# Cross-attention keys projected channels-first, scores in four 32-row tiles, key norm moved into the exponential

## The chip, the cores and the metric

One core of one Trainium2 chip runs the whole kernel in one launch. The metric is device time in microseconds. The engines named here are TensorE (PE, with its weight loads as PEld), VectorE (DVE), ScalarE (ACT), GpSimd (POOL) and the DMA queue of SyncE (SP).

## The reference

```python
x = x + xattn(layernorm(x), ctx, Wq, Wk, Wv)      # 512 tokens against 8192 context rows, 32 heads of 32
x = x + attn(layernorm(x), Wqkv, Wproj)           # causal, 16 heads of 64
x = x + ffn(layernorm(x), wq_gate, ..., s_down)   # 1024 -> 2816 -> 1024, integer weights with scales

# xattn: context rows m, heads h of 32 channels
q = rmsnorm(heads(x @ Wq.T));  k = rmsnorm(heads(ctx @ Wk.T));  v = heads(ctx @ Wv.T)
attn = softmax(einsum("hnd,hmd->hnm", q, k) * 32 ** -0.5)
out = einsum("hnm,hmd->hnd", attn, v)
```

x is [512, 1024] and the context [8192, 1024], all float32. `rmsnorm` divides each head's 32 channels by the root of their mean square (plus 1e-6). The change touches the first of the three lines only.

## The kernel before, in words

Products that need float32 accuracy from float16 inputs are split: each operand is a float16 high part and a float16 low part, and three products are summed, high·high, high·low, low·high (`SPLIT_TERMS`, `split_product` at L1179, its matmul at L1183).

The cross-attention makes two passes of 16 heads over the context. A pass has 32 chunks (`NCH`) of 256 context rows, so there are 64 **stages**. A stage has 16 **units** u, each one pair of heads against one tile of 128 context rows (2 tiles, `MT`). On PE a unit is (`stage` at L1279):

- the scores of two heads, 2 matmuls of 512 columns (L1292). `kT` holds for each head a stack of 128 rows: high, low, high, low parts of its 32 channels, and `qT` the matching stack high, high, low, low. One matmul of 128 rows so sums four split terms of one head.
- in every second unit the product of probabilities and values of an earlier group of four heads (`times_values`, L1249): four float32 products, each into its own 32 PSUM partitions (two matmul records each).
- 6 matmuls of 512 columns that project keys and values of the **next** chunk (`chunk_item`, L1183): 96 a stage, 48 for keys and 48 for values, context rows on partitions.
- in four units 8 transposes (L1230) that turn the stacked keys to channels on partitions.

The other engines work in the same order of units. ACT takes two heads' scores from two PSUM banks with one exponential of 1024 columns (L975), copies projections out of PSUM (L882 keys, L885 values, L888 turned stacks), and makes the high parts of keys (L894) and of the context (L872). The four score banks are used in pairs: unit u+1 fills one pair while ACT reads the other, and PE waits for the exponential of unit u-2. DVE adds the probabilities into per-head sums (L1143), adds the outputs (L1116), makes the context's low parts (L1029) and the keys' inverse norms (`key_stats`: a sum L1058, then a Newton inverse root in steps of one instruction, each waiting for the one before, L1059 and L1013 to L1017). POOL squares keys (L829), scales them by their norm (L831) and makes the low parts of the stack (L834), through `key_tile`.

Before stage 0 the early part loads and splits weights, and projects and turns the queries (`early`, L1183 and L1204) and the keys and values of chunk 0. After the last stage of a pass the softmax denominators are summed and inverted (L1262, L1270, L1123). The self-attention (scores L676, products with values L697) and the feed-forward part follow; they stay as they are. SP issues the loads in the order written.

What PE waits for before a unit's scores, and what it writes:

```python
at_least(pe, probs_ready, n - 1)
for k in range(2):
    last = nc.tensor.matmul(ps[:, SCORES + 2 * (u % 2) + k, :],
                            kT[b][:, head + k, t * P:(t + 1) * P], qT[p][:, head + k, :],
                            start=True, stop=True)
```

Of the kernel before, what the change touches and what calls it, by code (L numbers as in the profile page):

```python
# [27 lines left out]
SPLIT_TERMS = ((0, 0), (0, 1), (1, 0))  # L28


def build_perceiver(nc, x, ctx_t, wq_t, wkv_t, wqkv_t, wproj_t, wg_t, wu_t, wd_t, s_gate, s_up, s_down, out):
# [13 lines left out]
    UNITS = GP * MT * 2  # L45
# [5 lines left out]
    with ExitStack() as stack:  # L51
# [21 lines left out]
        qT = [region(64 + 16 * p, 16, F16).rearrange("p (h n) -> p h n", n=N) for p in range(PASSES)]  # L73
        kT = [region(96 + 8 * b, 8, F16).rearrange("p (h m) -> p h m", m=CM) for b in range(2)]
        values = [region(112 + 4 * b, 4).rearrange("p (t c) -> p t c", c=KW) for b in range(2)]
        ctx_f = region(120, 8).rearrange("p (d m) -> p d m", m=CM)
        ctx_hl = [pair(128 + 8 * b, 8, CM) for b in range(2)]
        keys = [region(144 + 2 * t, 2).rearrange("p (h d) -> p h d", d=DH1) for t in range(MT)]
        key_stack = [region(148 + 4 * t, 4, F16).rearrange("p (h s d) -> p h s d", s=4, d=DH1) for t in range(MT)]
        keys_sq = [region(148 + 4 * t, 2).rearrange("p (h d) -> p h d", d=DH1) for t in range(MT)]  # L80
        probs = [region(156 + 4 * b, 4) for b in range(4)]
# [8 lines left out]
        q_stack = [region(96 + 8 * b, 8, F16).rearrange("p (h s d) -> p h s d", s=4, d=DH1) for b in range(2)]  # L90
# [28 lines left out]
        slots = [region(a, 4) for a in (214, 158, 162, 116, 120, 124, 64, 68, 0, 4, 8, 12, 16, 20, 24, 28)]  # L119
# [12 lines left out]
        rs_key = [sb(f"rs_key{t}", [P, HP], F32) for t in range(MT)]  # L132
# [26 lines left out]
        q_stacked = sem("q_stacked")  # L159
        key_sq_ready = sem("key_sq_ready")  # L160
        key_rs_ready = sem("key_rs_ready")
        key_normed = sem("key_normed")
        key_hi = sem("key_hi")
        key_stacked = sem("key_stacked")
# [53 lines left out]
        for t in range(TT):  # L218
            early.append(("q", t, 0))
            if t >= 2:  # L220
                early += [("qt", t - 2, b) for b in range(H1 // 8)]
            early.append(("q", t, 1))
        for t in range(MT):
            early.append(("key", t, 0))
            early += [("qt", TT - 2 + t, b) for b in range(H1 // 8)]
        work_no = {task: n for n, task in enumerate(early)}
        W0 = len(early) - MT

        def key_no(c, t):

            return work_no["key", t, 0] if isinstance(c, int) and c == 0 else c * NT + (W0 + t)

        TASKS = [("K", 0, 0), ("K", 1, 0), ("T", 0, 0), ("T", 0, 1), ("V", 0, 0), ("T", 1, 0), ("T", 1, 1), ("V", 1, 0)]
        TASK_BANK = [0, 1, 1, 1, 0, 0, 0, 1]
        TASK_FREE = [-1, 0, 2, 3, 1, 5, 6, 4]
        NT = len(TASKS)


        products = [(TASKS.index((kind, t, 0)), i, i == 3 * DC - 1) for kind in "KV" for t in range(MT) for i in range(3 * DC)]
        PER_STEP = len(products) // UNITS
        T_STEPS = {9: ("T", 0, 0), 10: ("T", 0, 1), 13: ("T", 1, 0), 14: ("T", 1, 1)}
        per_step = [products[u * PER_STEP:(u + 1) * PER_STEP] +
                    [(TASKS.index(T_STEPS[u]), i, i == 7) for i in range(8) if u in T_STEPS] for u in range(UNITS)]
        task_end = {it[0]: u for u, its in enumerate(per_step) for it in its if it[2]}
        assert sorted(task_end, key=task_end.get) == list(range(NT))


        FRONT_LN1 = 0
        FRONT_BACK = FRONT_LN1 + 2 * TT
        FRONT_LN2 = FRONT_BACK + 2 * TT
        FRONT_LN3 = FRONT_LN2 + 2 * TT
# [1114 lines left out]
```

## Time and profile before

| What | Value |
|---|---|
| time, median of 3 runs | 3201.16 us (3199.89 to 3202.56) |
| span of the profiled execution | 3201.6 us |
| busy: PE, DVE, ACT, POOL | 3061.0, 2455.0, 1902.1, 813.3 us |
| granted clock of TensorE, mean over the span | 0.994 |
| stage 0 starts, stage 63 starts | 122.08 us, 2630.91 us |

The page gives the profiled execution's span, and its own time is not printed apart; the span lies within the three times. Busy PE counts overlapping matmuls by their modelled ends, so distances from start to start are read instead: they say how long a group really holds the engine.

### The profile page before, as it was taken

Reading aid. Unit: us, or ns where it says so; the run is one execution under the profiler, and the core shown is the slowest. Engines: PE = TensorE matmul, PEld = TensorE weight load, DVE = VectorE, ACT = ScalarE, POOL = GpSimd, SP = SyncE. Lnnn points to the kernel's source line nnn. Section 1 sums busy time; section 2 is a strip of 40 time slices with the busy share of each in tenths; the row PEclk is TensorE's granted clock in tenths of the full one; section 3 lists DMA queues with packets and bytes.
Section 4 is the critical chain, followed back from the end, with each engine's and each line's share of the span. In section 5 each row is a group of like instructions: output and inputs, shape, how many; then the busy total and the mean of one; then the engine's idle time right before and its main releaser. Section 6 shows DMA issues by size and latency. Waiting matters only on the chain.

```text
span 3201.6 us, 50742 instructions
## 1 busy us (share of the span) xinstructions
PE 3061.0 (96%) x17153; PEld 1226.4 (38%) x17153; DVE 2455.0 (77%) x3662; ACT 1902.1 (59%) x2180; POOL 813.3 (25%) x425
## 2 busy tenths in 40 slices
PE   7899999999999999998999999999999998999999
PEld 3333333333333333333333333333333333444444
DVE  7688888888888888878888888888888887356651
ACT  5666666666666666665666666666666663343550
POOL 1323333333333333323333333333333320000110
PEclk9999999999999999999999999999999999999999
DMA  4100000000000000021000000000000002201650
GB/s 183 54 27 27 26 26 26 26 26 26 26 26 26 26 26 26 28 66 66 27 26 26 26 26 26 26 26 26 26 26 26 26 14 91 88 1 38 197 173 27
DMA packets 29547, 138.91 MB, mean 43 GB/s; under 512 B 3488, under 2 KB 3488, under 8 KB 21280
## 3 DMA queue, kind: packets, MB, share of 16 engines
q1 hardware_dynamic: 29472, 137.92, 12.6%
q8 instruction: 46, 0.75, 0.1%
q14 instruction: 29, 0.24, 0.0%
HBM read 135.81 MB, written 2.10 MB: 43 GB/s over the span
## 4 chain that ended last, share of the span: by engine, by line
PE 67%; DVE 12%; issue 9%; ACT 6%; POOL 4%; DMA 1%; ACTq 1%; SPq 0%; DVEq 0%
PE ps L1183 41%; PE ps L1249 11%; PE ps L1292 10%; ACT arena L975 5%; POOL arena L831 4%; DVE arena L1143 3%; PE ps L1230 2%; DVE nt_v L1058 1%; DVE nt_t L1015 1%; DVE nt_t L1016 1%; PE ps L676 1%; PE ps L697 1%; DVE nt_y L1017 1%; DVE arena L1025 1%; DMA arena<-in_ctx_t 1%
## 5 line engine op out<-in xcount | busy, mean ns | idle before, releaser
L1183 PE MATMUL ps<-arena 128*128 128x512 f16 x8192 | 1952.7, 380 | 12.1 <-DVE arena L1047 7.6
L1143 DVE TENSOR_TENSOR arena<-arena 128x1024 f32<-128x1024 f32 x1008 | 1482.7, 1486 | 380.9 <-ACT arena L975 378.1
L1183 PEld LDWEIGHTS ps<-arena 128*128 128x128 f16 x8192 | 756.8, 98 | 1287.9 <-issue 451.4
L975 ACT ACTIVATE arena<-ps 128x1024 f32<-128x1024 f32 x1024 | 1030.8, 1022 | 244.0 <-PE ps L1292 242.0
L1292 PE MATMUL ps<-arena 128*128 128x512 f16 x2048 | 610.0, 380 | 79.7 <-ACT arena L975 79.5
L1249 PE MATMUL ps<-arena 128*32 128x512 f32 x4096 | 546.0, 605 | 3.9 <-DVE rden L1123 3.9
L829 POOL TENSOR_TENSOR arena<-arena 128x512 f32<-128x512 f32 x128 | 239.4, 1870 | 1083.3 <-ACT arena L882 1083.3
L831 POOL TENSOR_TENSOR arena<-arena,rs_key 128x512 f32<-128x512 f32 x128 | 257.5, 2012 | 526.7 <-DVE rs_key L1017 526.7
L888 ACT ACTIVATE arena<-ps 128x1024 f16<-128x1024 f16 x256 | 262.3, 1025 | 191.6 <-PE ps L1230 191.6
L894 ACT ACTIVATE arena<-arena 128x1024 f16<-128x1024 f32 x128 | 135.3, 1057 | 322.0 <-POOL arena L831 321.9
L834 POOL TENSOR_TENSOR arena<-arena 128x1024 f16<-128x1024 f32 x128 | 275.8, 2154 | 151.2 <-ACT arena L894 151.2
L1292 PEld LDWEIGHTS ps<-arena 128*128 128x128 f16 x2048 | 179.2, 98 | 288.3 <-ACT arena L975 132.9
L1116 DVE TENSOR_TENSOR arena<-ps,arena 128x512 f32<-128x512 f32 x248 | 169.2, 682 | 0.0
L1249 PEld LDWEIGHTS ps<-arena 128*32 128x32 f32 x4096 | 80.8, 108 | 221.8 <-issue 215.4
L1230 PEld LDWEIGHTS ps<-ident,arena 128*128 128x128 f16 x2048 | 135.6, 98 | 61.3 <-issue 0.9
L1230 PE MATMUL ps<-ident,arena 128*128 128x128 f16 x2048 | 156.1, 219 | 0.5 <-POOL arena L834 0.5
L1029 DVE SCALAR_TENSOR_TENSOR arena<-arena 128x2048 f16<-128x2048 f32 x64 | 146.3, 2285 | 0.0
L424 POOL TENSOR_TENSOR arena<-arena 128x512 f16<-128x512 f32 x22 | 25.4, 1154 | 441.5 <-ACT arena L491 441.5
L882 ACT ACTIVATE arena<-ps 128x512 f32<-128x512 f32 x128 | 75.9, 593 | 92.6 <-PE ps L1183 92.6
L872 ACT ACTIVATE arena<-arena 128x2048 f16<-128x2048 f32 x64 | 121.8, 1902 | 8.1 <-DMA arena<-in_ctx_t 8.1
L1025 DVE SCALAR_TENSOR_TENSOR arena<-arena 128x1024 f16<-128x1024 f32 x56 | 75.8, 1383 | 53.6 <-ACT arena L861 53.3
L885 ACT ACTIVATE arena<-ps 128x512 f32<-128x512 f32 x128 | 75.9, 593 | 56.7 <-PE ps L1183 56.7
(85 smaller groups left out, 1214.7 us busy)
## 6 DMA issues: line engine op xcount, KB each, us to landing
arena<-in_ctx_t SPq DMA_DIRECT2D x64, 1024.0 KB, 4.9
arena<-in_wqkv_t SPq DMA_DIRECT2D x24, 512.0 KB, 3.7
arena<-in_wg_t SPq DMA_DIRECT2D x22, 512.0 KB, 3.6
arena<-in_wu_t SPq DMA_DIRECT2D x22, 512.0 KB, 4.7
arena<-in_wd_t SPq DMA_DIRECT2D x22, 512.0 KB, 4.9
arena<-in_wkv_t SPq DMA_DIRECT2D x16, 512.0 KB, 4.9
arena<-in_wq_t SPq DMA_DIRECT2D x8, 512.0 KB, 9.7
arena<-in_wproj_t SPq DMA_DIRECT2D x8, 512.0 KB, 3.6
```

The costliest lines, as they stand in the source:

```text
L829: nc.gpsimd.tensor_tensor(keys_sq[t], keys[t], keys[t], ALU.mult).then_inc(key_sq_ready, 1)
L831: nc.gpsimd.tensor_tensor(keys[t], keys[t], rs_key[t][:, :].unsqueeze(2).to_broadcast([P, HP, DH1]), ALU.mult).then_inc(key_normed, 1)
L834: nc.gpsimd.tensor_tensor(key_stack[t][:, :, 1::2, :], keys[t].unsqueeze(2).to_broadcast([P, HP, 2, DH1]), key_stack[t][:, :, 0::2, :], AL ...
L888: nc.scalar.activation(kT[b][:, 8 * h:8 * h + 8, t * P:(t + 1) * P], ps[:, bank, :].bitcast(F16).rearrange("p (h m) -> p h m", m=P), ACT.C ...
L975: nc.scalar.activation(probs[u % 4], ps[:, SCORES + 2 * (u % 2):SCORES + 2 * (u % 2) + 2, :] .rearrange("p a n -> p (a n)"), ACT.Exp, scal ...
L1029: nc.vector.scalar_tensor_tensor(ctx_hl[b][1], ctx_f, ACT_SCALE, ctx_hl[b][0], ALU.mult, ALU.subtract).then_inc(ctx_split, 1)
L1116: ins = nc.vector.tensor_tensor(att[:, p * GP + g], ps[:, bank, :], att[:, p * GP + g], ALU.add)
L1143: ins = nc.vector.tensor_tensor(acc, acc, probs[u % 4], ALU.add)
L1183: return nc.tensor.matmul(dst, left[a](d), right[b_](d), start=(i == 0), stop=last_item)
L1230: ins = nc.tensor.transpose(bank.bitcast(F16)[:, i * P:(i + 1) * P], key_stack[t][:, 8 * h + i].rearrange("p s d -> p (s d)"), ident16[:, :])
L1249: last = nc.tensor.matmul(ps[32 * j:32 * j + 32, OUTS + g % 2, :], values[b][:, t, (head + j) * DH1:(head + j + 1) * DH1], probs[(2 * q + ...
L1292: last = nc.tensor.matmul(ps[:, SCORES + 2 * (u % 2) + k, :], kT[b][:, head + k, t * P:(t + 1) * P], qT[p][:, head + k, :], start=True, st ...
```

## The change

Keys are projected the other way round: weights are the stationary operand and the context is the moving one, so that the key bank comes out with 128 channels (four heads) on partitions and 256 context rows as columns. Nothing has to be turned. A chunk takes 4 such groups of 24 matmuls of 256 columns, 96 in place of 48 of 512.

Keys are no longer scaled by their norm. High and low parts are split directly from PSUM (ACT L874, DVE L1051), and the inverse norm, with the score's factor, is the per-partition scale of the exponential (ACT L969), since the scores have context rows on partitions. The norms come from squares (ACT L880), four float32 products with a block of ones (PE L1223), a copy (DVE L1056), two transposes (PE L1231), and the same Newton steps as before, one chain of 32 columns in place of two of 16 (DVE L1064, L1004 to L1008).

A stage has 8 **steps** in place of 16 units, each four heads against one tile of 128 context rows. Its scores are 12 matmuls of 512 columns (L1337): three split terms for each of four heads, each head on its own 32 partitions and in its own PSUM bank. All four score banks are written by one step, and PE waits before them until all four exponentials of the step before are done. The exponentials are four of 512 columns, and the probability sums one of 2048 columns (DVE L1163). Values of the next chunk are projected in steps 0 to 3, keys of the chunk after that in steps 4 to 7. POOL has nothing left to do in the stages. The context's high and low parts come in two halves.

In the early part the queries' split has two parts in place of four stacked ones, so 16 transposes a token tile in place of 32; the splits of the first pass's weights are spread 2, 2, 2, 2 over the token tiles in place of 2, 3, 3; the second pass's weights are split in stages 0 and 1; chunk 1's keys are projected before stage 0. The loads on SP are reordered to suit, with the second pass's weights in slots of their own.

```diff
-    UNITS = GP * MT * 2
+    STEPS = GP * MT
+    QUAD = 4
...
-        qT = [region(64 + 16 * p, 16, F16).rearrange("p (h n) -> p h n", n=N) for p in range(PASSES)]
-        kT = [region(96 + 8 * b, 8, F16).rearrange("p (h m) -> p h m", m=CM) for b in range(2)]
+        qT = [region(80 + 8 * v, 8, F16).rearrange("p (g n) -> p g n", n=N) for v in range(2)]
+        kT = [pair(96 + 4 * b, 4, CM) for b in range(2)]
...
-        EARLY_SPLITS = (2, 3, 3, 4)
+        EARLY_SPLITS = (2, 2, 2, 2)
...
             def stage(s, b, p):
...
+                for u in range(STEPS):
+                    n = s * STEPS + u
+                    if u == 0 and there(s, 1):
+                        key_high(s + 1, 1 - b, 1)
+                    if u in (2, 4) and there(s, 1):
+                        at_least(act, pv_done, s * STEPS)
+                        value_copy(s + 1, 1 - b, u // 2 - 1)
+                    if u == 6 and there(s, 2):
+                        key_high(s + 2, b, 0)
+                    if u == 0:
+                        act.wait_ge(key_rs_ready, s + 1)
+                    g, t = group_of(u)
                     act.wait_ge(scores_ready, n + 1)
-                    at_least(act, pv_done, s * (UNITS // 2) + (u // 2 - 1))
-                    at_least(act, probs_summed, n - 3)
-                    nc.scalar.activation(probs[u % 4], ps[:, SCORES + 2 * (u % 2):SCORES + 2 * (u % 2) + 2, :]
-                                         .rearrange("p a n -> p (a n)"), ACT.Exp,
-                                         scale=DH1 ** -0.5 / ACT_SCALE ** 2).then_inc(probs_ready, 1)
+                    at_least(act, pv_done, n - 1)
+                    at_least(act, probs_summed, n - 1)
+                    for j in range(QUAD):
+                        head = QUAD * g + j
+                        nc.scalar.activation(probs[u % 2][:, j], ps[:, SCORES + j, :], ACT.Exp,
+                                             scale=rs_key[b][:, t, head:head + 1]).then_inc(probs_ready, 1)
...
+            def key_items(c, b, p, g):
+
+                if g == 0:
+                    pe.wait_ge(ctx_split, c * 2 + 2)
+                left = [lambda d, v=v: v[:, d, g * P:(g + 1) * P] for v in wkv[p]]
+                right = [lambda d, v=v: v[:, d, :] for v in ctx_hl[b]]
+                bank = ps[:, task_bank((KEY0, KEY1)[g // 2], b), g % 2 * CM:(g % 2 + 1) * CM]
+                for i in range(3 * DC):
+                    last = split_product(bank, left, right, i, i == 3 * DC - 1)
...
+            def key_product(c, b, p, half, free, count):
+
+                if half == 0:
+                    pe.wait_ge(w_split, W_KV2)
+                pe.wait_ge(free, count)
...
             def stage(s, b, p):
...
+                for u in range(STEPS):
+                    g, t = group_of(u)
+                    n = s * STEPS + u
+                    at_least(pe, probs_ready, QUAD * n)
+                    if u in (0, 4):
+                        pe.wait_ge(key_lo, s * 2 + (u // 4 + 1))
+                    for k, (a, c) in enumerate(SPLIT_TERMS):
+                        for j in range(QUAD):
+                            rows = slice(32 * j, 32 * j + 32)
+                            last = nc.tensor.matmul(ps[:, SCORES + j, :], kT[b][a][rows, g, t * P:(t + 1) * P],
+                                                    qT[c][rows, p * GP + g, :], start=(k == 0),
+                                                    stop=(k == len(SPLIT_TERMS) - 1))
                     last.then_inc(scores_ready, 1)
```

On PE, in stage 0, units 2 and 3 before (L1292 scores, L1249 values, L1183 projections):

```order
L1292 MATMUL ps<-arena 128x512 x2
L1183 MATMUL ps<-arena 128x512 x6
L1292 MATMUL ps<-arena 128x512 x2
L1249 MATMUL ps<-arena 32x512 x4
L1183 MATMUL ps<-arena 128x512 x6
```

and steps 3 and 4 of the same stage in the changed kernel (L1337 scores, L1248 values, L1194 projections):

```order
L1337 MATMUL ps<-arena 128x512 x12
L1248 MATMUL ps<-arena 32x512 x4
L1194 MATMUL ps<-arena 128x512 x12
L1337 MATMUL ps<-arena 128x512 x12
L1248 MATMUL ps<-arena 32x512 x4
L1194 MATMUL ps<-arena 128x256 x24
```

Scores and values now follow each other in every step, and projections come in one block between them.

On ACT, steps 4 to 6 of stage 0 of the changed kernel (L864 copies values, L969 exponentials, L858 the context's high half, L847 a weight split that only stages 0, 1, 32 and 33 have, L874 and L880 the keys' high part and squares):

```order
L864 ACTIVATE arena<-ps 128x512 [waits value_ready]
L969 ACTIVATE arena<-ps,arena 128x512 [waits probs_summed,pv_done,scores_ready]
L969 ACTIVATE arena<-ps,arena 128x512 x3
L858 ACTIVATE arena<-arena 128x1024 [waits ctx_loaded]
L969 ACTIVATE arena<-ps,arena 128x512 [waits probs_summed,pv_done,scores_ready]
L969 ACTIVATE arena<-ps,arena 128x512 x3
L847 ACTIVATE arena<-arena 128x1024 [waits w_loaded16]
L858 ACTIVATE arena<-arena 128x1024 [waits ctx_loaded]
L874 ACTIVATE arena<-ps 128x512 [waits key_ready]
L969 ACTIVATE arena<-ps,arena 128x512 [waits probs_summed,pv_done,scores_ready]
L969 ACTIVATE arena<-ps,arena 128x512 x3
L880 ACTIVATE arena<-ps 128x512 [waits sums_ready]
```

The copies out of PSUM stand ahead of a step's exponentials, and the context and the squares behind them.

## Rows read from the trace of the kernel before

**Rows 1.** The page: busy engines, and the engines of the chain that ended last

```profile
PE 3061.0 (96%) x17153; PEld 1226.4 (38%) x17153; DVE 2455.0 (77%) x3662; ACT 1902.1 (59%) x2180; POOL 813.3 (25%) x425
...
PE 67%; DVE 12%; issue 9%; ACT 6%; POOL 4%; DMA 1%; ACTq 1%; SPq 0%; DVEq 0%
```

**Rows 2.** Timeline of PE, one stage: start, length, line, count [idle before <-releaser]

```profile
1502.96 0.60 PE L1292 MATMUL ps<-arena 128*128 128x512 f16 x2 [1.20 <-ACT arena L975]
1503.50 1.07 PE L1249 MATMUL ps<-arena 128*32 128x512 f32 x8
1504.50 1.47 PE L1183 MATMUL ps<-arena 128*128 128x512 f16 x6
1505.80 0.61 PE L1230 MATMUL ps<-ident,arena 128*128 128x128 f16 x8
1506.25 0.59 PE L1292 MATMUL ps<-arena 128*128 128x512 f16 x2
1506.68 1.46 PE L1183 MATMUL ps<-arena 128*128 128x512 f16 x6
...
1522.63 0.59 PE L1292 MATMUL ps<-arena 128*128 128x512 f16 x2
...
1542.58 0.60 PE L1292 MATMUL ps<-arena 128*128 128x512 f16 x2
```

**Rows 3.** Waits over the span: who for whom, us in total, times, longest

```profile
PE ps L1292 <- ACT arena L975: 79.5, 65, 3.8
```

**Rows 4.** Groups of instructions by form: busy us, mean ns of one

```profile
L1292 PEld LDWEIGHTS ps<-arena 128*128 128x128 f16 x2048 | 179.2, 98 | 288.3 <-ACT arena L975 132.9 <-issue 5.1
L676 PEld LDWEIGHTS ps<-arena 64*128 64x128 f32 x128 | 18.8, 184 | 14.8 <-issue 10.6 <-ACT arena L438 3.9 <-ACT arena L455 0.2
L487 ACT ACTIVATE arena<-ps,sg 128x512 f32<-128x512 f32 x22 | 15.1, 687 | 15.0 <-PE ps L1183 15.0
```

**Rows 5.** Timeline of PE in the self-attention: a product on 64 rows between full ones

```profile
2808.38 0.60 PE L687 MATMUL ps<-ident,arena 128*128 128x128 f32 x4
2808.91 1.12 PE L676 MATMUL ps<-arena 64*128 64x512 f32 x2
2809.96 1.04 PE L1183 MATMUL ps<-arena 128*128 128x512 f16 x4
```

**Rows 6.** Timeline of ACT in the same stage as rows 2

```profile
1502.81 0.59 ACT L882 ACTIVATE arena<-ps 128x512 f32<-128x512 f32 x1
1503.28 1.94 ACT L975 ACTIVATE arena<-ps 128x1024 f32<-128x1024 f32 x2
...
1523.41 1.02 ACT L975 ACTIVATE arena<-ps 128x1024 f32<-128x1024 f32 x1
```

**Rows 7.** Timeline of DVE in that stage

```profile
1519.80 1.23 DVE L1143 TENSOR_TENSOR arena<-arena 128x1024 f32<-128x1024 f32 x1 [0.27 <-ACT arena L975]
...
1530.09 2.29 DVE L1029 SCALAR_TENSOR_TENSOR arena<-arena 128x2048 f16<-128x2048 f32 x1
```

**Rows 8.** Timelines of PE and DVE around the last query product, before stage 0

```profile
77.45 12.13 PE L1183 MATMUL ps<-arena 128*128 128x512 f16 x48
...
122.08 0.59 PE L1292 MATMUL ps<-arena 128*128 128x512 f16 x2
...
87.05 1.22 DVE L1078 TENSOR_REDUCE nt_v<-arena 128x32 f32<-128x1024 f32 x1 [4.29 <-POOL arena L846]
...
90.54 0.19 DVE L1017 SCALAR_TENSOR_TENSOR rs_q<-nt_t,nt_y 128x32 f32<-128x32 f32 x1
```

**Rows 9.** Timeline of PE in stage 63 and behind it

```profile
2630.91 1.03 PE L1292 MATMUL ps<-arena 128*128 128x512 f16 x4
...
2643.43 0.65 PE L1270 MATMUL ps<-ident,arena 128*128 128x128 f32 x4
...
2652.57 1.92 PE L1249 MATMUL ps<-arena 128*32 128x512 f32 x16 [0.79 <-DVE rden L1123]
...
2657.82 1.91 PE L640 MATMUL ps<-ident,arena 128*128 128x128 f32 x16
```

More of the change, by code:

```diff
@@ L299, in stages, with there @@
                 emit(base + 1, 1, p)
-                with eng.Fori(0, (NCH - 4) // 2) as i:
+                with eng.Fori(0, (NCH - 6) // 2) as i:
                     for b in range(2):
                         emit(i * 2 + (base + 2 + b), b, p)
-                emit(base + NCH - 2, 0, p)
-                emit(base + NCH - 1, 1, p)
+                for k in range(4):
+                    emit(base + NCH - 4 + k, k % 2, p)
+        def there(s, ahead):
+            return not (isinstance(s, int) and s + ahead >= STAGES)
         def last_of_pass(s):
@@ L849, in _ @@
                                         ALU.mult).then_inc(q_normed, 1)
-            for t in range(MT):
-                key_tile(0, t)
-            stages(pool, stage)
             self_attention_and_ffn_pool(pool)
@@ L934, in _ @@
                 if t >= 2:
-                    for h in range(H1 // 8):
-                        early_out(("qt", t - 2, h))
+                    for v in range(2):
+                        early_out(("qt", t - 2, v))
                 if t >= 1:
@@ L1136, in stage @@
                         invert(*due)
-                    dve.wait_ge(probs_ready, n + 1)
-                    at_least(dve, probs_summed, n - 1)
-                    acc = prob_sum[:, head * N:(head + 2) * N]
+                    if u % 2 == 0 and not (p == 0 and first and u == 0):
+                        done = u // 2 - 1
+                        add_outs(s * GP + done, p - 1 if first and u == 0 else p, done % GP, OUTS + done % 2,
+                                 (first and u > 0) or (second and u == 0))
@@ new lines, in sums, with turn_sums @@
+            def sums(c, b):
+                pe.wait_ge(key_lo, c * 2 + 2)
+                for j in range(QUAD):
+                    last = nc.tensor.matmul(ps[32 * j:32 * j + 32, task_bank(SUMS, 1 - b), 0:CM], head_ones[:, :],
+                                            keys_sq[:, j, :], start=True, stop=True)
+                last.then_inc(sums_ready, 1)
+            def turn_sums(c, b):
+                pe.wait_ge(sums_out, c + 1)
+                for t in range(MT):
+                    last = nc.tensor.transpose(ps[:, task_bank(SUMS, 1 - b), CM + t * P:CM + (t + 1) * P],
+                                               key_sums[:, t * P:(t + 1) * P], ident[:, :])
+                last.then_inc(sums_turned, 1)
```

546 lines of the change are left out of this document (272 added, 274 removed).

## The prediction

> **What bounds the kernel now.** I read the page first: PE is busy 96% of the span and carries 67% of the chain that ended last, DVE comes next with 77% and 12% [rows 1]. So I went to PE's timeline and measured from start to start, since lengths there include an overlapping tail. One stage, from the scores at 1502.96 us to the same scores at 1542.58, takes 39.62 us [rows 2]. Its parts by start-to-start distance:
>
> - six projection matmuls hold PE 1.30 us (1504.50 to 1505.80), 0.217 us each; 16 such blocks: 20.8 us;
> - a unit's two scores hold it 0.43 us when a projection follows (1506.25 to 1506.68) and 0.54 when values follow (1502.96 to 1503.50): the switch from full matmuls to 32-column ones costs 0.11. Eight of each: 7.7 us;
> - a block of four value products holds it 1.00 us (1503.50 to 1504.50), the way back included: 8.0 us;
> - eight transposes hold it 0.45 us (1505.80 to 1506.25), 0.056 each with its weight load: 1.8 us.
>
> Together 38.3 us. The other 1.3 us is the wait for ACT that stands in the first row; the table of waits has 65 of them, one a stage [rows 2, 3]. PE is the bound, then, with one hand-off stall a stage. Stages 0 to 62 take 2630.91 - 122.08 = 2508.8 us [rows 8, 9], 12.7 more than 63 x 39.62: denominators and weight splits, which I keep.
>
> **The change on PE, for one stage.** *Projections.* 48 value matmuls of 512 columns stay. 96 key matmuls of 256 columns replace 48 of 512. The two pitches, 0.217 at 512 and 0.056 at 128, lie on a line that gives 0.109 at 256 [rows 2]; 96 x 0.109 = 10.5 against 10.4. Sum 20.9 us. *Transposes and the stall* go: -1.8 and -1.3. *Norm work added:* four float32 products of 256 columns, half of the 1.00 us of a value block, and two float32 transposes, for which the four of [rows 9] at 0.65 us are a bound: 0.5 + 0.3 = 0.8 us. *Values* stay at 8 x 1.00.
>
> *Scores* are what decides. Before, 32 matmuls a stage; now 8 blocks of 12. If four 32-row tiles run side by side, a block is three rounds of 0.217 = 0.65 us; the instructions must also be fed, and 0.056 per matmul with its load is the fastest pace the trace shows [rows 2], so 12 x 0.056 = 0.67. The trace has no row tiles running together, so this is bounded from both sides: 0.65 below, and 12 x 0.217 = 2.60 above if nothing overlaps. The nearest rows are the value blocks. One float32 product of 512 columns alone, on 64 rows, holds PE 1.05 us (2808.91 to 2809.96) [rows 5]; four of them in column tiles hold it 1.00 [rows 2]. Tiles in the other direction do overlap fully, so I take 0.67. Each block also needs two switches, into row tiles and on to column tiles. Full to column tiles costs 0.11 [rows 2]; the 64-row product holds PE 1.05 us with its way in and out [rows 5], 0.05 more than a value block with its way out, so entering row tiles seems no dearer. I take 0.10 each: 0.87 us a block, 7.0 us a stage, where 7.7 stood.
>
> Stage: 20.9 + 7.0 + 8.0 + 0.8 = 36.7 us with rounding up, 36.6 unrounded, against 39.6: **3.0 us less**.
>
> The Trainium skill (TensorE: Matmul & The Clock Gate, Measured speedup vs the span model) reports 3.07 times, not 4, for four row tiles with K=32 and N=512. By that, as an estimate, a round would be 4 x 0.217 / 3.07 = 0.28 us, a block 0.85 before switches, a stage 1.4 us longer; no row here shows it, and the value blocks speak for more.
>
> **Do the others keep up?** A step is about 4.57 us. Scores end, ACT starts 0.19 us later (1522.63 + 0.59 = 1523.22, ACT at 1523.41) [rows 2, 6], and PE does 1.00 of values and 2.60 of projections with 0.2 of switches before it wants the four banks back, 3.6 us after the end of the scores. The four exponentials of 512 columns: one of that size starts 0.47 us before its successor [rows 6]; with a scale read from a tensor one takes 0.69 in all [rows 4]. So they last 3 x 0.47 + 0.69 = 2.1 us at the least and 4 x 0.69 = 2.8 at the most, and are done 2.3 to 3.0 us after the scores. Slack 0.6 to 1.3 us. The single set of score banks is thus covered by the projections; without them (stage 63) it costs. What stands ahead of the exponentials, a copy of 0.59, runs under the 0.87 of the scores. What stands behind them, a context half of about 1.0 (half of a 2048-column pass), ends at 4.0 of 4.57. ACT per stage: 32 x 0.47 to 0.69, plus 6 copies of 0.5 and 2 of 1.0: 20 to 27 of 36.6. DVE: a sum of 2048 columns twice 1.14, 2.29 as the 2048-column row shows, times 8 = 18.3; 4 output adds of 0.7; two context halves 2.3; two key low parts 1.4; the copy 0.4; 12 Newton-chain steps of 0.22 = 2.7: 28 of 36.6 [rows 7, 8]. The longest pile is step 2, where add, norm chain and sum end 6.8 us after the scores; the exponentials that need this sum come two steps, 9.1 us, later. POOL leaves the loop, which only takes work away. I cost all three at nothing; their cover is PE's 36.6.
>
> **Before stage 0.** Two banks of turned queries fewer, each a copy of about 1.0 us like the 1024-column exponentials [rows 6], save some 2 us before the last query product: it starts near 75.4, not 77.45, and ends near 82.2. Then a new wait. The keys' product needs all eight splits of the first pass's weights, and the last two now stand behind the norms of the fourth token tile on DVE: the reduction before started at 87.05, 2 us earlier now, and lasts with its chain 3.7 us (87.05 to 90.73) [rows 8]; two splits of 1.2 to 1.8 follow. PE idles from 82.2 to about 91.5, where before it went on. From there it has 4 products of 5.2, two further of 5.2 for chunk 1, query transposes 1.8, sums 0.8, and some 5 of hand-offs around the key parts: 39. Stage 0 starts near **130.5**, not 122.1; but 10.4 of that is chunk 1's keys, which stage 62 no longer does.
>
> **The end.** Stage 62 has four steps with values and four without projections, stage 63 eight without. Such a step is a ring: 0.1 + 0.67 + 0.16 of tail, 0.19 to ACT, 2.1 of exponentials, 0.06 back: 3.3 us. Stage 62: 4 x 4.57 + 0.8 + 4 x 3.3 = 32.2. Stage 63: 8 x 3.3 = 26.4 plus the tail of 5.3 that stood from 2652.57 to 2657.82: 31.7, against 26.9 from 2630.91 to 2657.82 now [rows 9]. What follows, 3201.6 - 2657.8 = 543.8, stays.
>
> **The sum.** 130.5 + 62 x 36.6 + 32.2 + 31.7 + 12.7 + 543.8 = 3020. It is made against the span of 3201.6, 0.4 above the median of the runs, so nothing is added: **3020 us**, 181 faster. The break-even lies at 181 / 504 = 0.36 us more per score block (63 stages of 8), a block of 1.03 us, or 86 ns for each of the 12 matmuls. Within 0.2% (6 us) I call it the same.
>
> **Rivals.**
>
> *Row tiles overlap only in part, or small hand-offs add up (0.25).* The switch of modes is unmeasured in one direction, the second term of a head goes into rows still streaming its first, and four banks are written at once. With 0.85 a block instead of 0.67 it is 3020 + 504 x 0.18 = 3111; with 0.1 us of new stall a step, 3070. For it: nothing in the trace has four row tiles. Against: the value blocks.
>
> *Weight loads set the pace (0.14), slower than before.* The place is the 12 loads of a score block. A full float16 load lasts 98 ns and hides under a 512-column matmul; the float32 load into 64 rows lasts 184 [rows 4]. Four tiles side by side leave only 54 ns per load. If loads go one behind the other at 98 ns, a block is 1.18 and the time 3020 + 504 x 0.51 = 3277; at 184, 3790; with no overlap of tiles at all, 2.60 and 3993. It decides from 86 ns a matmul on. Against it: the transposes take a full load every 56 ns [rows 2], so 98 is mostly latency. Also here belongs that the matmuls are not taken as tiles.
>
> The Trainium skill (TensorE: Matmul & The Clock Gate, LDWEIGHTS) says that a 32x128 load takes as long as a 128x128 one, its columns over 1.2 GHz, 107 ns: as an estimate, twelve in a row would be 1.28 us and the time 3020 + 504 x 0.61 = 3327. This trace has full float16 loads at 56 ns a pair, faster than that, and is silent on row tiles.
>
> *No change (0.02).* A gain on PE eaten by ACT: the ring of exponentials would have to last 4.9 us, 1.3 more than PE's cover; only exponentials near 1.0 us each would do that, and [rows 4, 6] speak against it.
>
> **How the numbers follow.** The forecast has 0.59, with its own range 2985 to 3065 (0.65 a block and no switch cost: 3020 - 504 x 0.07 = 2985; 0.09 more: 3065). The partial case adds up to 3111 and a little stall, 3150. Range **2985 to 3150**, which leaves out the 0.14 and 0.02 and little else. Faster 0.84, same 0.02, slower 0.14.
>
> **What would show it.** Right: a steady stage of 36.6 us on PE; score blocks starting 0.75 to 0.87 before their values; no wait for ACT before L1337 in steps with projections; key matmuls at a pitch of 0.109; DVE's sums at 2.29; POOL without work in the loop; PE idle some 9 us before the first key product; stage 63 in about 32 us. Wrong: score blocks over 1.03 us; waits for L969 once a step; weight loads of L1337 end to end; 2048-column sums so long that ACT waits for L1163.

## The result, and the profile after

| What | Before | Changed | Predicted |
|---|---|---|---|
| time, median | 3201.86 us (4 runs) | 3007.56 us (4 runs, 3006.19 to 3008.62) | 3020 (2985 to 3150) |
| ratio of times | 1 | 0.9391, 95% interval 0.9378 to 0.9405 | 0.943 |
| span of the profiled execution | 3201.6 us | 3004.9 us | |
| start of stage 0 | 122.08 us | 131.22 us | 130.5 |
| one steady stage | 39.62 us | 36.42 us | 36.6 |
| stages 0 to 61 | | 2262.2 us | 2269.2 + 12.7 |
| stage 62, stage 63 with what follows it | 26.9 (stage 63) | 31.9, 34.3 us | 32.2, 31.7 |
| the rest | 543.8 us | 545.2 us | 543.8 |

The change makes the kernel 194 us faster. The page of the changed kernel, in the place of [rows 1]:

```profile
PE 2921.0 (97%) x22849; PEld 1363.9 (45%) x22849; DVE 2060.7 (69%) x2574; ACT 1837.6 (61%) x3004; POOL 44.9 (1%) x46
```

PE is still the bound, and more so. The stretch from stage 0 to the end of stage 61, as busy time per engine in the order PE, PEld, DVE, ACT, POOL:

```profile
131.22:2393.45 2262.23, 2262.09 (x19509) 1054.55 (x19510) 1668.60 (x1753) 1542.10 (x2498) 0.00 (x0) 1.00 0.09 32
```

In 2262 us PE shows 0.14 us of idle time, at the full granted clock of 1.00, and the table of waits has no wait of PE in this stretch. By this profile nothing that ACT, DVE or POOL does in these stages is on the path; the experiments test it. The timeline of PE answers to [rows 2]; these are step 7 of one stage and steps 0, 1, 2 and 4 of the next:

```profile
1514.97 0.83 PE L1337 MATMUL ps<-arena 32*128 32x512 f16 x12
1515.73 1.07 PE L1248 MATMUL ps<-arena 128*32 128x512 f32 x8
1516.73 2.79 PE L1194 MATMUL ps<-arena 128*128 128x256 f16 x24
1519.45 0.83 PE L1337 MATMUL ps<-arena 32*128 32x512 f16 x12
1520.21 1.07 PE L1248 MATMUL ps<-arena 128*32 128x512 f32 x8
1521.21 2.76 PE L1194 MATMUL ps<-arena 128*128 128x512 f16 x12
1523.90 0.83 PE L1337 MATMUL ps<-arena 32*128 32x512 f16 x12
1524.66 1.07 PE L1248 MATMUL ps<-arena 128*32 128x512 f32 x8
1525.54 0.61 PE L1223 MATMUL ps<-arena 128*32 128x256 f32 x8
1526.09 2.76 PE L1194 MATMUL ps<-arena 128*128 128x512 f16 x12
1528.78 0.83 PE L1337 MATMUL ps<-arena 32*128 32x512 f16 x12
1529.54 1.06 PE L1248 MATMUL ps<-arena 128*32 128x512 f32 x8
1530.54 0.44 PE L1231 MATMUL ps<-ident,arena 128*128 128x128 f32 x2
1530.81 2.75 PE L1194 MATMUL ps<-arena 128*128 128x512 f16 x12
...
1537.95 0.83 PE L1337 MATMUL ps<-arena 32*128 32x512 f16 x12
```

Read by starts: a score block to its values 0.76 us, values 1.00, value projections 2.69, key projections 2.72, sums 0.43 more than a step without them, transposes 0.27. A stage is 8 x 0.76 + 8 x 1.00 + 4 x 2.69 + 4 x 2.72 + 0.43 + 0.27 = 36.4 us, and 1501.53 to 1537.95, step 4 to step 4, is 36.42.

ACT and DVE in steps 4 and 5 of the first of these two stages answer to [rows 6, 7]:

```profile
1501.70 0.60 ACT L864 ACTIVATE arena<-ps 128x512 f32<-128x512 f32 x1 [1.31 <-PE ps L1194]
1502.41 2.42 ACT L969 ACTIVATE arena<-ps,arena 128x512 f32<-128x512 f32 x4
1504.71 1.07 ACT L858 ACTIVATE arena<-arena 128x1024 f16<-128x1024 f32 x1
1506.89 2.42 ACT L969 ACTIVATE arena<-ps,arena 128x512 f32<-128x512 f32 x4 [1.11 <-PE ps L1337]
```

```profile
1503.42 0.69 DVE L1122 TENSOR_TENSOR arena<-ps,arena 128x512 f32<-128x512 f32 x1 [0.71 <-PE ps L1248]
1504.87 2.29 DVE L1163 TENSOR_TENSOR arena<-arena 128x2048 f32<-128x2048 f32 x1 [0.76 <-ACT arena L969]
1507.08 1.22 DVE L1021 SCALAR_TENSOR_TENSOR arena<-arena 128x1024 f16<-128x1024 f32 x1
```

Four exponentials last 2.42 us, between the 2.1 and 2.8 of the prediction. They end at 1504.83, and PE takes the banks again at 1506.01 (the next score block, not shown): 1.2 us of slack.

Before stage 0, where the prediction saw a new wait, and in the steps without projections (timelines of PE):

```profile
74.22 7.05 PE L1194 MATMUL ps<-arena 128*128 128x512 f16 x24
91.63 6.92 PE L1194 MATMUL ps<-arena 128*128 128x256 f16 x48 [10.36 <-DVE arena L1016]
...
2415.31 0.83 PE L1337 MATMUL ps<-arena 32*128 32x512 f16 x12 [1.54 <-ACT arena L969]
2416.06 1.06 PE L1248 MATMUL ps<-arena 128*32 128x512 f32 x8
2418.66 0.83 PE L1337 MATMUL ps<-arena 32*128 32x512 f16 x12 [1.54 <-ACT arena L969]
```

PE idles 10.4 us for the weight splits (L1016). The wait has a second price: the key products behind it take 6.92 us in place of the 5.40 of the next ones, because the granted clock stood at its lower level, 0.50 or 1.2 GHz, for their first 3 us:

```profile
91.63:94.60 2.97, 2.97 (x15) 2.10 (x16) 1.21 (x1) 0.00 (x0) 0.00 (x0) 0.50 0.00 0
```

A step without projections is a ring: scores, then their exponentials, then the next scores, each waiting for the one before. The ring of a step without projections lasts 2418.66 - 2415.31 = 3.35 us.

### The profile page after: what moved, and what is told of

It is laid out like the page before. It is cut to its first block and busy times, and to the rows that moved or that the text cites. A ratio compares the mean times of both kernels' runs of the same rounds, so it can differ in the third digit from the quotient of the medians.

```text
span 3004.9 us, 56843 instructions
## 1 busy us (share of the span) xinstructions
PE 2921.0 (97%) x22849; PEld 1363.9 (45%) x22849; DVE 2060.7 (69%) x2574; ACT 1837.6 (61%) x3004; POOL 44.9 (1%) x46
## 5 line engine op out<-in xcount | busy, mean ns | idle before, releaser
L1194 PE MATMUL ps<-arena 128*128 128x256 f16 (+1 forms) x11264 | 1874.5, 322 | 24.5 <-DVE arena L1016 10.7
L969 ACT ACTIVATE arena<-ps,arena 128x512 f32<-128x512 f32 x2048 | 1241.0, 689 | 458.9 <-PE ps L1337 446.5
L1194 PEld LDWEIGHTS ps<-arena 128*128 128x128 f16 x11264 | 1062.7, 98 | 978.9 <-issue 366.7
L1163 DVE TENSOR_TENSOR arena<-arena 128x2048 f32<-128x2048 f32 x504 | 1154.0, 2290 | 302.2 <-ACT arena L969 302.1
L1248 PE MATMUL ps<-arena 128*32 128x512 f32 x4096 | 545.5, 605 | 2.3 <-DVE rden L1129 1.4
L1337 PE MATMUL ps<-arena 32*128 32x512 f16 x6144 | 422.8, 378 | 13.1 <-ACT arena L969 13.1
L1337 PEld LDWEIGHTS ps<-arena 32*128 32x128 f16 x6144 | 112.8, 92 | 238.8 <-issue 158.5
L864 ACT ACTIVATE arena<-ps 128x512 f32<-128x512 f32 x128 | 76.4, 597 | 194.1 <-PE ps L1194 194.1
L1248 PEld LDWEIGHTS ps<-arena 128*32 128x32 f32 x4096 | 80.6, 107 | 219.9 <-issue 191.9
L1051 DVE SCALAR_TENSOR_TENSOR arena<-ps,arena 128x512 f16<-128x512 f32 x128 | 87.9, 687 | 107.3 <-ACT arena L880 107.3
L1021 DVE SCALAR_TENSOR_TENSOR arena<-arena 128x1024 f16<-128x1024 f32 x128 | 155.3, 1215 | 4.3 <-ACT arena L858 4.3
L874 ACT ACTIVATE arena<-ps 128x512 f16<-128x512 f32 x128 | 76.5, 598 | 114.3 <-PE ps L1194 114.3
L858 ACT ACTIVATE arena<-arena 128x1024 f16<-128x1024 f32 x128 | 136.9, 1072 | 6.2 <-DMA arena<-in_ctx_t 6.2
L1016 DVE SCALAR_TENSOR_TENSOR arena<-arena 128x1024 f16<-128x1024 f32 x56 | 72.9, 1324 | 47.2 <-ACT arena L847 47.2
L880 ACT ACTIVATE arena<-ps 128x512 f32<-128x512 f32 x128 | 78.9, 616 | 0.0
L559 DVE TENSOR_REDUCE code_max<-arena 128x1 f32<-128x1024 int32 x66 | 76.8, 1209 | 0.0
L539 DVE CUSTOM_DVE_ANT_0 ps<-ps,arena 128x128 f32<-128x128 f32 (+1 forms) x64 | 31.9, 499 | 59.7 <-PE ps L670 59.5
L847 ACT ACTIVATE arena<-arena 128x1024 f16<-128x1024 f32 x56 | 58.2, 1058 | 14.2 <-DMA arena<-in_wq_t 9.6
## 6 DMA issues: line engine op xcount, KB each, us to landing
arena<-in_wq_t SPq DMA_DIRECT2D x8, 512.0 KB, 10.4
```

What stands on the lines that cost most here:

```text
L559: nc.vector.tensor_reduce(code_max[:, n:n + 1], w_stage[n % 4].bitcast(I32), AX_X, ALU.max, apply_absolute_value=True).then_inc(codes_chec ...
L858: nc.scalar.activation(ctx_hl[b][0][:, 4 * half:4 * half + 4], ctx_f[:, 4 * half:4 * half + 4], ACT.Copy, scale=ACT_SCALE).then_inc(ctx_hi ...
L874: nc.scalar.activation(kT[b][0][:, 2 * half:2 * half + 2], key_bank(half, b), ACT.Copy, scale=KEY_SCALE / PROD).then_inc(key_hi, 1)
L880: nc.scalar.activation(keys_sq[:, 2 * half:2 * half + 2], key_bank(half, b), ACT.Square, scale=1.0 / PROD).then_inc(key_squared, 1)
L969: nc.scalar.activation(probs[u % 2][:, j], ps[:, SCORES + j, :], ACT.Exp, scale=rs_key[b][:, t, head:head + 1]).then_inc(probs_ready, 1)
L1021: nc.vector.scalar_tensor_tensor(ctx_hl[b][1][at], ctx_f[at], ACT_SCALE, ctx_hl[b][0][at], ALU.mult, ALU.subtract).then_inc(ctx_split, 1)
```

## The experiments

Two theories stood against each other. The first is the prediction's: in the stages the time is PE's stream of columns, and all else is hidden behind it. The second is that something else sets the time: weight loads, the exponentials, DVE, or a stall that could have been taken out of the old kernel cheaply. Times below are medians of 4 runs. Ratios are to runs of the kernel before made beside each, whose medians were 3200.8 to 3203.2. The interval of a ratio is about 5 us wide to each side, so differences of 5 to 10 us from the changed kernel rest on the traces.

### A fourth term in the score block

```diff
-                    for k, (a, c) in enumerate(SPLIT_TERMS):
+                    for k, (a, c) in enumerate(SPLIT_TERMS + ((1, 1),)):
```

> The changed kernel with a fourth split term (low times low) in each score block: 16 matmuls of 512 columns on four row tiles in place of 12. Theory A (four tiles stream side by side, a round of four costs one stream of 512 columns, 0.217 us): a block 0.217 us longer, 504 blocks beside projections or rings, so 504 x 0.217 = 109 us more, about 3115. Theory B (each matmul pays for its own stream and only partly overlaps): more than 150 us more. Theory C (PE is not the bound, an exponential or a sum sets the step): under 30 us more.

Measured 3117.74 us (ratio to before 0.9734, interval 0.9718 to 0.9751), 110 us more than the changed kernel. On PE's timeline:

```profile
1503.27 1.04 PE L1337 MATMUL ps<-arena 32*128 32x512 f16 x16
1504.24 1.06 PE L1248 MATMUL ps<-arena 128*32 128x512 f32 x8
```

The block grows from 0.76 to 0.97 us. Four more matmuls on four row tiles cost one stream of 512 columns, 0.21 us, so the tiles overlap fully. The rival of a partial overlap falls.

### Fewer columns in the score matmuls

```diff
-                            last = nc.tensor.matmul(ps[:, SCORES + j, :], kT[b][a][rows, g, t * P:(t + 1) * P],
-                                                    qT[c][rows, p * GP + g, :], start=(k == 0),
+                            last = nc.tensor.matmul(ps[:, SCORES + j, 0:N // 2], kT[b][a][rows, g, t * P:(t + 1) * P],
+                                                    qT[c][rows, p * GP + g, 0:N // 2], start=(k == 0),
```

> Score matmuls stream 256 columns in place of 512 (the scores of the second half of the tokens are not computed; the exponentials read what the banks hold). Theory A (streams set the block): a round is 0.109, a block 0.33 in place of 0.65, 504 x 0.32 = 163 us less, about 2845. Theory L (the 12 weight loads or the feeding of instructions set it, at 54 ns each): no change, about 3008. In between: the pace at which 12 loads can be fed, read from the block's length. It needs the banks back 0.3 us earlier, which the exponentials' slack of 1.2 us covers.

The same with `N // 4`:

> Score matmuls stream 128 columns only (scores of three quarters of the tokens are not computed). Streams alone would make a round 0.056 and a block 0.17 us in place of 0.33 in half_columns: 504 x 0.16 = 81 us less than half_columns (2847), about 2766. If 12 weight loads have a floor of their own, it shows here first: at 27 ns a load (the most that half_columns allows) the block stays at 0.33 and the time at 2847. The block's length tells where the floor is, and with it how far the changed kernel is from it.

Both kernels leave out a part of the scores, so their output is not the reference's; they serve for timing alone. Measured 2847.27 us (ratio 0.8890, interval 0.8875 to 0.8905), 160 less than the changed kernel, and 2764.71 (0.8629, 0.8614 to 0.8643), another 83 less. The score blocks of the first and of the second, and the weight loads of the second:

```profile
1503.71 0.51 PE L1337 MATMUL ps<-arena 32*128 32x256 f16 x12
1504.15 1.06 PE L1248 MATMUL ps<-arena 128*32 128x512 f32 x8
```

```profile
1505.06 0.35 PE L1337 MATMUL ps<-arena 32*128 32x128 f16 x12
1505.34 1.07 PE L1248 MATMUL ps<-arena 128*32 128x512 f32 x8
```

```profile
1505.06 0.17 PEld L1337 LDWEIGHTS ps<-arena 32*128 32x128 f16 x12 [0.21 <-issue]
```

The block is 0.76, 0.44 and 0.28 us for 512, 256 and 128 columns: three streams (0.65, 0.33, 0.17) and a constant 0.11. I put the constant down to the switch to the value products; no run took it apart. Even at 0.28 us for 12 matmuls and their 12 loads no floor shows: the twelve loads themselves pass in 0.17 us, 14 ns each, side by side. The rival in which loads set the pace, with its point of decision at 86 ns, falls with a wide margin; so does the working by which feeding takes 56 ns each. It also follows that nothing else was near the bound: a steady stage went from 36.42 to 33.86 and 32.58 us, eight times 0.32 and eight times 0.16 less, although PE came back for the score banks 0.5 us sooner in each step.

### The order of the twelve

```diff
-                    for k, (a, c) in enumerate(SPLIT_TERMS):
-                        for j in range(QUAD):
+                    for j in range(QUAD):
+                        for k, (a, c) in enumerate(SPLIT_TERMS):
```

> Same 12 matmuls a block, but written head by head: three terms on one row tile, then the next tile. Theory A (matmuls start in the order written and a tile holds its successor until it is free): the next tile starts with the third term of the one before, so a block lasts 4 x 2 + 1 = 9 rounds of 0.217 = 1.95 us in place of 0.65, 504 x 1.30 = 655 us more, about 3660. If the queue lets later tiles overtake, no change. If tiles never overlapped at all, the order could not matter either: the same as the changed kernel.

Measured 3016.63 us (ratio 0.9417, interval 0.9401 to 0.9432): 9 us more, not 655. The block takes 0.78 us in place of 0.76 (1502.76 to 1503.54), which is 10 us over 504 blocks:

```profile
1502.76 0.85 PE L1337 MATMUL ps<-arena 32*128 32x512 f16 x12
1503.54 1.07 PE L1248 MATMUL ps<-arena 128*32 128x512 f32 x8
```

and in the stretch from 1502.76 to 1502.80 the trace of that line has (durations in ns, least, median, most, then the first and the last start)

```profile
L1337 PE MATMUL ps<-arena x4: 384/384/385, 1502.8 to 1502.8; 32*128 32x512 f16 x4
```

Four matmuls start within 0.04 us, though the first three written are for one tile. The records don't name their tile. If the first three ran on one tile one after the other, only one could have started here, and the block would have come near the 1.95 us of the expectation; so I read these four as being on four tiles, with later tiles started before earlier ones have finished their list. That the tiles overlap was shown by the other runs. What this one shows by itself is that the order within the block hardly matters: the expectation's first theory was wrong, and its second, of later tiles that overtake, fits.

### How well are the exponentials covered?

A fifth exponential a step, written where nothing reads it:

```diff
                     at_least(act, probs_summed, n - 1)
+                    at_least(act, extra_done, n)
+                    nc.scalar.activation(region(158, 2), ps[:, SCORES, :], ACT.Exp,
+                                         scale=rs_key[b][:, t, QUAD * g:QUAD * g + 1]).then_inc(extra_done, 1)
```

> Each step of the changed kernel gets a fifth exponential of 512 columns (a copy of the first, written where nothing reads it), ahead of its four: 0.58 us more of ACT a step. Theory A (a slack of about 1.2 us a step behind the exponentials): hidden beside projections, paid in the 12 steps without them, 12 x 0.58 = 7 us, and perhaps a little in steps 4 to 6, where ACT has a context half and key copies: 7 to 30 us more. Rival (ACT close to the bound): 504 x 0.58 = 290 us more.

and, the other way, a fixed number as the scale, which leaves the keys' norm out of the result:

```diff
-                                             scale=rs_key[b][:, t, head:head + 1]).then_inc(probs_ready, 1)
+                                             scale=DH1 ** -0.5 / (ACT_SCALE * KEY_SCALE)).then_inc(probs_ready, 1)
```

> The exponentials of the changed kernel take one fixed number as scale in place of the keys' inverse norms read from SBUF (the norm is left out of the result; it is still computed). Theory A (exponentials are covered by projections): only the 12 steps without projections can gain, 0.1 to 0.5 us each, 0 to 6 us less. Rival (ACT on the path in every step): 504 x 0.1 = 50 us less or more.

Measured 3019.97 us (ratio 0.9433, interval 0.9417 to 0.9448), 12 us more, and 3002.47 us (0.9378, 0.9363 to 0.9394), 5 us less. With the fixed scale an exponential takes 602 ns in place of 689, 87 less:

```profile
L969 ACT ACTIVATE arena<-ps 128x512 f32<-128x512 f32 x2048 | 1057.4, 602 | 549.5 <-PE ps L1337 537.0 <-issue 1.0
```

and the ring of a step without projections shrinks to 3.00 us (2419.29 - 2416.29):

```profile
2416.29 0.83 PE L1337 MATMUL ps<-arena 32*128 32x512 f16 x12 [1.18 <-ACT arena L969]
...
2419.29 0.83 PE L1337 MATMUL ps<-arena 32*128 32x512 f16 x12 [1.18 <-ACT arena L969]
```

12 such steps x 0.35 = 4.2 us, about what was measured. The fifth exponential, 0.58 us a step, would cost 292 us over 504 steps if ACT were on the path, but a steady stage is 36.42 us with it as without it. Of the 12 us, 12 x 0.58 = 7 are the steps without projections. Stages 0, 1, 32 and 33, where ACT also splits weights and waits of 0.2 to 0.5 us now appear, are 2 us longer together. Most of the rest is TensorE's clock. PE now idles about 2 us in such a step, and in some of the steps that follow the granted clock is 0.50, at which a score block takes 1.39 us from start to start in place of 0.76 and the step 4.57 us in place of 3.93:

```profile
2435.47 0.83 PE L1341 MATMUL ps<-arena 32*128 32x512 f16 x12 [2.16 <-ACT arena L973]
...
2439.40 1.47 PE L1341 MATMUL ps<-arena 32*128 32x512 f16 x12 [1.84 <-ACT arena L973]
```

```profile
2439.40:2441.00 1.60, 1.60 (x16) 0.48 (x20) 1.60 (x1) 0.08 (x1) 0.00 (x0) 0.50 0.05 10
```

In the changed kernel, with waits of 1.54 us, the clock stayed at 1.00 through these steps. Taken together, the two runs show that the exponentials are covered in the steady stages, and that the norm as their scale costs nothing except at the end.

### Work back on POOL

```diff
+            def stage(s, b, p):
+                for u in range(STEPS):
+                    n = s * STEPS + u
+                    pool.wait_ge(scores_ready, n + 1)
+                    for x in range(2):
+                        at_least(pool, extra_done, n * 2 + x - 1)
+                        nc.gpsimd.tensor_tensor(region(160 + 2 * x, 2), region(158, 2), region(158, 2),
+                                                ALU.mult).then_inc(extra_done, 1)
+            stages(pool, stage)
```

ACT and DVE wait for the last of these after the stages.

> The changed kernel with work put back on POOL: in each step two products of 512 columns in memory that nothing else reads. Before the change DVE's sums of 1024 columns took 1.23 us beside an idle POOL and up to 2.2 beside a busy one. Theory A (DVE is covered even so): sums of 2048 columns lengthen from 2.29 towards 3 to 4 us, the time stays within 15 us of 3008. Rival (POOL's absence is part of the gain): DVE passes the 4.5 us of a step and the time rises by 30 us or more.

Measured 3022.56 us (ratio 0.9439, interval 0.9424 to 0.9455), 15 more. DVE's sums went from a mean of 2290 ns to 2674:

```profile
L1174 DVE TENSOR_TENSOR arena<-arena 128x2048 f32<-128x2048 f32 x504 | 1347.5, 2674 | 99.8 <-ACT arena L979 93.3
```

At the end PE shows a wait of 6.48 us that the changed kernel has as 1.10, since DVE waits for POOL's queue to empty, which is an artefact of this experiment. Waits of PE for DVE's splits stand in two stages: 2.60 us in stage 2, which lasts 40.7 us, and 2.17 and 1.01 us in stage 34, which lasts 39.9 (not shown). The steady stages last 36.42 us as before. So POOL beside DVE slows DVE, and in the steady stages PE's cover bears it: the relief is real and worth nothing there, and some 8 us in the two stages with more work on DVE.

### What of the gain was a stall?

The kernel before, with one number changed:

```diff
-                        if task_end[t] + 3 == u:
+                        if task_end[t] + 4 == u:
```

> The kernel BEFORE the change, with one edit: ACT takes the high part of a key tile (which waits for POOL) one unit later, after the exponential of the next unit. Theory S (the 1.35 us a stage that PE waited for ACT came from this wait standing ahead of an exponential): that stall goes, up to 63 x 1.35 = 85 us less, about 3120, so that a good part of what the change gained could be had without it. Rival: the stall only moves to the turning of the keys, which waits for the same chain: within 20 us of 3201.

Measured 3167.73 us (ratio 0.9893, interval 0.9877 to 0.9910): 33 us less than before, neither 80 nor under 20. The wait for ACT is gone from the steady stages, and PE now waits for POOL before it turns the keys:

```profile
1535.77 0.62 PE L1230 MATMUL ps<-ident,arena 128*128 128x128 f16 x8 [0.62 <-POOL arena L834]
...
1574.80 0.62 PE L1230 MATMUL ps<-ident,arena 128*128 128x128 f16 x8 [0.62 <-POOL arena L834]
```

A stage is 1574.80 - 1535.77 = 39.03 us, 0.59 less than before. PE's waits for POOL there are 42.1 us in all, where 79.5 for ACT stood before [rows 3]. So moving one link of the keys' chain through ACT, DVE and POOL gives back less than half of the stall and moves the rest. The change took the chain away, and no wait of PE is left in its steady stages.

### A faster version

The two losses that the profile of the changed kernel shows outside the stages were tried next. First the early splits alone:

```diff
-        EARLY_SPLITS = (2, 2, 2, 2)
+        EARLY_SPLITS = (2, 3, 3, 0)
```

> The first pass's eight weight splits all before the last token tile's norms (2, 3, 3, 0 over the token tiles in place of 2, 2, 2, 2). Theory: the idle 10.4 us of PE before the first key product is this wait alone and goes, the first key product then starts when the last query product ends: 8 to 11 us less, about 2998, and stage 0 starts near 121. Rival: the splits' loads or the context's load are late instead, or the norm chain delays the last query tile: 0 to 4 us less.

Measured 3000.76 us (ratio 0.9369, interval 0.9354 to 0.9385), 7 less: between theory and rival. Stage 0 starts at 124.77, 6.5 us sooner. The 10.4 us wait is gone, but the next one appears behind the first key product, for its low part:

```profile
73.89 12.76 PE L1194 MATMUL ps<-arena 128*128 128x512 f16 x72
86.49 0.61 PE L1307 MATMUL ps<-ident,arena 128*128 128x128 f16 x8
92.73 1.03 PE L1307 MATMUL ps<-ident,arena 128*128 128x128 f16 x8 [5.63 <-DVE arena L1051]
```

ACT stands there in the wait for the last query tile's norm (POOL L837), with the keys' copy behind it:

```profile
89.76 1.06 ACT L885 ACTIVATE arena<-arena 128x1024 f16<-128x1024 f32 x1 [7.71 <-POOL arena L837]
```

So the second version keeps the splits 2, 3, 3, 0, orders that chain too, and fills the banks in pairs where nothing covers the exponentials:

```diff
-            q_high(TT - 1)
             key_high(0, 0, 0)
             key_square(0, 0, 0)
-            for v in range(2):
-                early_out(("qt", TT - 2, v))
+            early_out(("qt", TT - 2, 0))
+            q_high(TT - 1)
+            early_out(("qt", TT - 2, 1))
+            for half in range(2):
+                ctx_hi(1, 1, half)
...
-                    at_least(pe, probs_ready, QUAD * n)
...
+                    for part in ((0, 1), (2, 3)) if alone(s, u) else ((0, 1, 2, 3),):
+                        at_least(pe, probs_ready, QUAD * n - 3 + part[-1])
+                        for k, (a, c) in enumerate(SPLIT_TERMS):
+                            for j in part:
...
+                        last.then_inc(scores_ready, 1 if alone(s, u) else 2)
```

(`alone` holds for stage 63 and the last three steps of stage 62. DVE's order follows ACT's, and chunk 1's context is no longer split before the last queries.)

> A try for a faster version, three edits outside the steady stages. (1) Splits 2, 3, 3, 0 as in early_splits. (2) Before stage 0 the context of chunk 1 is split after the queries in place of before the last query product, and the first keys' high and low parts come before the last query tile's: the waits of 5.5 and 5.6 us that early_splits shows should go, 6 to 11 us. (3) In the 11 last steps without projections the score block is made in two pairs of tiles, the first pair as soon as two banks are free: PE then works 2.65 us a step where the ring lasts 3.36: 0.7 x 11 = 8 us. Together 14 to 19 us below early_splits, about 2984; if only one of the two works, 2990 to 2995.

Measured **2983.73 us** (ratio 0.9322, interval 0.9306 to 0.9337), 24 less than the changed kernel and 218 less than before. Stage 0 starts 17.6 us sooner, at 113.64 in place of 131.22:

```profile
70.38 10.59 PE L1205 MATMUL ps<-arena 128*128 128x512 f16 x72 [0.29 <-ACT arena L904]
80.81 0.61 PE L1318 MATMUL ps<-ident,arena 128*128 128x128 f16 x8
82.87 0.62 PE L1318 MATMUL ps<-ident,arena 128*128 128x128 f16 x8 [1.46 <-DVE arena L1059]
...
113.64 0.83 PE L1349 MATMUL ps<-arena 32*128 32x512 f16 x12
```

The rest, some 7 us, is the end. Four steps by the starts of their value products take 10.2 us, 2.56 each in place of 3.35:

```profile
2400.78 1.06 PE L1259 MATMUL ps<-arena 128*32 128x512 f32 x8
...
2411.00 1.06 PE L1259 MATMUL ps<-arena 128*32 128x512 f32 x8
```

## Why the prediction was right

**Range and sign** held: 3007.6 against 3020, with 181 us of gain forecast and 194 measured. These are its steps, all on the profile's own spans:

- *PE is the bound and the other engines are covered.* Shown for the steady stages: 0.14 us of idle time in 62 stages, and 36.42 us a stage also with a fifth exponential and with a busy POOL. The "other 1.3 us" was read from the wait in the first of [rows 2], which stands ahead of that stage; the stage has one of the same 1.20 us of its own at 1514.34, so the number holds.
- *The score block.* Forecast 0.67 + 0.20 = 0.87 us. Measured 0.65 + 0.11 to the value products, and the projections before it run 2.69 to its start where 12 x 0.217 = 2.60 are streams, so 0.09 on the way in: 0.85. The 0.67 came from a floor of 56 ns for a matmul and its load, and that floor isn't there. It was luck that it did no harm: 0.65 and 0.67 happen to lie close.
- *The norm work.* Forecast 0.8, measured 0.43 + 0.27 = 0.70: the last value product before the sums gives back its switch, 0.88 in place of 1.00 us. The stage came to 36.42, 0.18 less than forecast; over 62 stages 11 us, the larger of the two errors in the stages. Score block and norm work make up more than that, and the switch into the key products takes 0.1 back.
- *The 12.7 us kept for denominators and weight splits* was the other mis-sized term. Stages 0 to 61 hold 2262.2 - 62 x 36.42 = 4 us beyond their own length: 5.4 in stages 31 and 32, where PE sums and turns the denominators, less 1.0 for stage 0, which has one value product block fewer. Before, waits for ACT of 0.80, 2.26, 3.79 and 1.20 us stood in stages 33 and 34 besides; in the changed kernel they have no counterpart.
- *The start.* Forecast a wait of 9.3 us from 82.2 to 91.5 and stage 0 at 130.5; measured 10.36 us up to 91.63, and 131.22. The wait is a loss inside a change that gains. The forecast didn't have what follows it, the lower clock of the first key products, which costs 6.92 - 5.40 = 1.5 us more.
- *The end.* Ring 3.3 forecast, 3.35 measured; stage 62 32.2 and 31.9. Stage 63 was 2.6 us too short in the forecast: the denominators between its steps, 1.1 us at each of two places, weren't counted in the ring.

The measured parts lie 20 us below the forecast in the stages (their length and the kept extras) and 5 above it elsewhere (start, stage 63 and the rest): 15 below on spans, 3004.9 against 3020. The two errors are of opposite sign, and so the total looks a little better than the stages do.

One bound of the prediction doesn't follow from its words. "0.65 a block and no switch cost" would be 0.22 us less in each of 504 blocks, 111 us and not 35, so 2985 isn't the time of that case but a smaller step down. The measured time lies inside the range all the same.

**Where the gain is from.** Per stage, from PE's starts: transposes 1.8, the stall 1.3, the scores 7.7 before and 8 x 0.85 = 6.8 now, 0.9; the norm's work takes 0.7 back, and key products of 256 columns 0.1. That is 3.2 us, as 39.62 - 36.42. The row tiles, which look like the heart of the change, bring the smallest of the three; most comes from keys that need no turning and from a chain through three engines that is gone. This division is arithmetic on the two timelines: no run had the new layout of the keys without the row tiles, or the reverse. Whether the stall could have been had off the old layout is answered in part by the run on the kernel before: 33 us came off by moving one instruction, so of its 79.5 us of waits [rows 3] a part was not a matter of the layout.

**The rivals.** The partial overlap fell with the fourth term, the weight loads with the shorter streams, and no change through ACT with the fifth exponential. The chance of 0.14 for slower was more than the mechanism deserved, but the trace of before had no row that could have told.

## What to carry to other kernels

When a layout change removes transposes, follow the whole chain that fed them; the engine that waits at its end is where a part of the gain shows, here 1.3 of 3.2 us a stage. A single set of PSUM banks between TensorE and ScalarE cost nothing here where the work between two fills (3.7 us) was longer than reading the banks (2.4 us), and the steps without that work are where to look for the remaining loss. After such a change read the start and the end apart from the stages: 24 us lay there, in orders written for the old kernel.

## What the runs showed of the hardware that was not expected

- Four row tiles of 32 x 128 stream side by side at full rate: 0.21 us for four matmuls of 512 columns (fourth term), and 12 matmuls with their loads in 0.17 us at 128 columns, 14 ns each (the run with `N // 4`), where full 128-row transposes with their loads take 56 ns each [rows 2].
- Written tile by tile, the twelve ran almost as fast as round by round (0.78 and 0.76 us a block): four start within 0.04 us although the first three written share a tile.
- Around each switch of tile form 0.09 to 0.12 us are lost that the streams don't explain, in every direction seen: full to row tiles 0.09 (2.69 against 12 x 0.217), row to column tiles 0.11 (0.76 against 3 x 0.217), and 0.12 more for values that lead back to full matmuls (1.00) than for values that lead to other column tiles (0.88).
- An exponential of 512 columns with a scale read from memory takes 689 ns, with a fixed scale 602, and four in a row 2.42 us. A DVE sum of 2048 columns took 2.29 us beside an idle POOL and 2.67 on average beside a busy one.
- After 10.36 us without work the granted clock was 0.50 for the first 3 us of key products. In the steps at the end, where PE idled 1.54 us in each, it stayed at 1.00; with a fifth exponential and waits of 2.1 us it fell to 0.50 in several of them.
